# Projected row groups handed out one per step, and the row ramps computed by GpSimd

### Which function is being tuned?

```python
x = x + _L0_conv_ref(_gn(x), ...)        # 3x3 conv with weights made per image
x = x + _L1_conv_ref(_gn(x), ...)
...
om = lax.conv_general_dilated(x, w_off, (1, 1), [(1, 1), (1, 1)], dimension_numbers=dn) + b_off
dy, dx, m = (om[:, :9], om[:, 9:18], jax.nn.sigmoid(om[:, 18:]))
py = dy + row + ky
px = dx + column + kx
sampled = jax.vmap(_bilinear)(x, py, px) * m[:, None]
y = jnp.einsum('nckhw,ock->nohw', sampled, w.reshape(Cout, C, 9)) + b
...                                      # batch norm over n, h, w, then relu
```

### What does the change do?

Each step now makes a fixed list of groups (`z_made`): for the band b that comes next, group 1 at b = 0, groups 2 and 3 at b = 1, then 4, 5, 6 and 7, and at b = 6 group 0 of the next pair. The first group's copies are issued by SyncE right after the offset window, ahead of the other window copy. TensorE's wait for the turned result moves to group 5. The row ramps and their clamp go from VectorE to GpSimd, which reads the offsets from a copy (`dys`) that ScalarE makes.

```diff
--- before.py
+++ after.py
@@ -101,7 +101,7 @@
 SAMPLE_AT = {0: 0, 1: 1, 2: 2, 4: 3, 5: 4, 6: 5}
 SPREAD_AT = {1: 0, 2: 1, 3: 2, 4: 3, 7: 4}
 DIST_AT = {1: 0, 2: 1, 3: 2, 4: 3, 7: 4}
-ROW_CLAMP_AT, OFFSETS_AT, OFFSET_HIGH_AT, TURN_AT = 1, 5, 7, 6
+OFFSETS_AT, OFFSET_HIGH_AT, TURN_AT = 5, 7, 6
 Z_OUT_AT = (1, 4)
 RESIDUAL_AT = (0, 0, 1, 0, 0, 0, 0)
 NORM1_AT, A_HIGH_AT = 3, (4, 7)
@@ -115,6 +115,7 @@
 EARLY_CONV_TAPS = ((0,), (3,), (1,), (4, 6), (2,), (5,), (7,), (8,))
 CONV_TAPS = ((), (), (), (), (), (0, 3, 1), (4,), (6, 2, 5, 7, 8))
 Z_AT = (1, 3)
+Z_TURN = 5
 SLOTS = 8
 STATS1 = ((0, 5), (0, 6), (0, 7), (1, 1), (1, 3), (1, 5), (1, 6))
 NORM1 = {3: (3, 0), 6: (3, 1), 0: (2, 2), 1: (2, 3)}
@@ -134,6 +135,14 @@
 def z_need(b):
 
     return min(ZGROUPS, (BAND * b + BAND + 2) // ZG + 1)
+
+
+def z_made(g):
+
+    q, b = divmod(g, BANDS)
+    ahead = {0: (1,), 1: (2, 3), 2: (4,), 3: (5,), 4: (6,), 5: (7,), 6: (ZGROUPS,)}[b]
+    made = [(q + j // ZGROUPS, j % ZGROUPS) for j in ahead if q + j // ZGROUPS < PAIRS]
+    return [(0, 0)] + made if g == 0 else made
 
 
 def z_part(q, j):
@@ -237,6 +246,7 @@
         xw = sb("xw", [128, 2, TAPS, GPX])
         rel = sb("rel", [128, 4 * QUADS, TAPS, SPAN + 1])
         mask = sb("mask", [128, 4 * QUADS * TAPS])
+        dys = sb("dys", [128, 4 * QUADS * TAPS])
         wy = sb("wy", [128, 2, 4 * QUADS, TAPS, SPAN])
         far = sb("far", [128, PAIRS * BANDS + 2])
         farthest, too_far, ones, band_row = (sb(n, [128, 1]) for n in ("farthest", "too_far", "ones", "band_row"))
@@ -256,7 +266,7 @@
         names = ("first_ld const_ld x1_st y_st x2_st om_st zeroed zeroed_p setup_v "
                  "st1_v gn1_v gn1_pe gn1_a kern_pe kern_v cw_pe sig_a gate_v dw_hi dw_lo nrm1 a_hi a_lo "
                  "cv_pe res_v st2_v gn2_v gn2_pe gn2_a nrm2 b_hi b_lo "
-                 "off_pe om_v oh_a oh_lo z_pe z_a pt_pe rel_v mask_a far_v clamp_v tent_p wy_p "
+                 "off_pe om_v oh_a oh_lo z_pe z_a pt_pe rel_p mask_a far_v clamp_p tent_p wy_p "
                  "d_pe dist_a xw_a v_pe prod_v y_v yt_pe ysb_a sty_v bn_v bn_pe bn_a f_a f_v "
                  "most_v far_max far_pe general_v fx_ld x1_there "
 
@@ -297,10 +307,6 @@
 
         def gn2_bank(q):
             return Vs[1] if q == 0 else Cv
-
-        def z_groups(g):
-            b = g % BANDS
-            return range(z_need(b - 1) if b else 0, z_need(b))
 
         asp_mem = asp[0:PX2, :, :, :].rearrange("p i r w -> p (i r w)").bitcast(F32)
         dw_mem = dw[0:PX2, :, :, :, :].rearrange("p a i t n -> p (a i t n)").bitcast(F32)
@@ -425,6 +431,8 @@
 
             def spread_blocks(m, part):
                 at = ZG * (m % ZSLOTS)
+                if m >= 3:
+                    sp.wait_ge(z_ld[m % 2], z_landed(m - 2, m % 2))
                 if m >= ZSLOTS:
                     sp.wait_ge(s["v_pe"], UNITS * QUADS * (z_last_step(m - ZSLOTS) + 1))
                 for i in range(2):
@@ -447,6 +455,9 @@
                 n = BANDS * (q + 2) + b
                 if 0 <= BANDS * q + b + 3 < BANDS * PAIRS:
                     offset_window(BANDS * q + b + 3)
+                fresh = [] if g1 is None else z_made(g1)
+                for part in fresh[0:1]:
+                    projected(*part)
                 if 0 <= n + 1 < BANDS * PAIRS:
                     conv_window(n + 1)
                 if b == 0 and 3 <= q + 3 < PAIRS:
@@ -474,14 +485,11 @@
                             sp.dma_start(x1_d[q + 1, :, i, :, c, :].rearrange("r o n -> o r n"),
                                          xa[64 * i:64 * i + OWN, (q + 1) % 3, c * YROWS * W:(c + 1) * YROWS * W]
                                          .rearrange("o (r n) -> o r n", r=YRP)).then_inc(s["x1_st"], 16)
-                fresh = [] if g1 is None else list(z_groups(g1))
-                if fresh:
-                    projected(g1 // BANDS, fresh[0])
                 if g2 is not None:
                     sp.wait_ge(s["om_v"], g2 + 1)
                     sp.dma_start(om_d[g2], om[:, :, :].rearrange("p r w -> p (r w)")).then_inc(s["om_st"], 16)
-                for j in fresh[1:]:
-                    projected(g1 // BANDS, j)
+                for part in fresh[1:]:
+                    projected(*part)
 
             sp.wait_ge(s["x1_st"], 32 * YCH * PAIRS)
             sp.wait_ge(s["nrm2"], CHUNKS * PAIRS)
@@ -636,7 +644,7 @@
                 pe.wait_ge(s["b_lo"], 2 * CHUNKS * q + 2 * (j // 2 + 1))
                 if n:
                     pe.wait_ge(s["z_a"], n)
-                if q and j == z_need(2):
+                if q and j == Z_TURN:
                     pe.wait_ge(s["ysb_a"], 2 * q)
                 for r in range(ZG):
                     for part in range(2):
@@ -704,7 +712,7 @@
             def turn_result(q):
                 pe.wait_ge(s["y_v"], QUADS * BANDS * (q + 1))
 
-                pe.wait_ge(s["z_a"], ZGROUPS * (q + 1) + (z_need(2) if q + 1 < PAIRS else 0))
+                pe.wait_ge(s["z_a"], ZGROUPS * (q + 1) + (Z_TURN if q + 1 < PAIRS else 0))
                 for c in range(2 * YCH):
                     last = nc.tensor.transpose(Zp[0:PX2, 128 * c:128 * c + 128], y_of(q % 2, c), ident[:, :])
                 last.then_inc(s["yt_pe"], 1)
@@ -722,8 +730,8 @@
                         sample(q, b, SAMPLE_AT[h])
                     if g1 is not None:
                         if h in Z_AT:
-                            for j in z_groups(g1)[Z_AT.index(h):Z_AT.index(h) + 1]:
-                                project(g1 // BANDS, j)
+                            for part in z_made(g1)[Z_AT.index(h):Z_AT.index(h) + 1]:
+                                project(*part)
                     if g2 is not None:
                         for k in OFF_TAPS[h]:
                             offset_tap(g2, k)
@@ -882,7 +890,8 @@
                 act.wait_ge(s["pt_pe"], g + 1)
                 if g:
                     act.wait_ge(s["wy_p"], g)
-                f(mask[:, :].rearrange("p (a k) -> p a k", k=TAPS), turned()[:, :, 2 * TAPS:CH], ACT.Sigmoid)\
+                f(mask[:, :].rearrange("p (a k) -> p a k", k=TAPS), turned()[:, :, 2 * TAPS:CH], ACT.Sigmoid)
+                f(dys[:, :].rearrange("p (a k) -> p a k", k=TAPS), turned()[:, :, TAPS:2 * TAPS], ACT.Copy)\
                     .then_inc(s["mask_a"], 1)
 
             def column_distance(g, j):
@@ -927,8 +936,8 @@
                             column_distance(g1, DIST_AT[h])
                             column_tents(g1, DIST_AT[h])
                         if h in Z_OUT_AT:
-                            for j in z_groups(g1)[Z_OUT_AT.index(h):Z_OUT_AT.index(h) + 1]:
-                                projected(g1 // BANDS, j)
+                            for part in z_made(g1)[Z_OUT_AT.index(h):Z_OUT_AT.index(h) + 1]:
+                                projected(*part)
                     if h == 3:
                         if b == 0 and is_pair(q + 1):
                             gn2_sd(q + 1)
@@ -1110,21 +1119,10 @@
                     in1=ramp[:, :].rearrange("p (r w) -> p r w", w=BLK), op0=ALU.mult, op1=ALU.add)\
                     .then_inc(s["om_v"], 1)
 
-            def row_offsets(g):
-                dve.wait_ge(s["pt_pe"], g + 1)
+            def offset_reach(g):
                 dve.wait_ge(s["mask_a"], g + 1)
-                dy = turned()[:, :, TAPS:2 * TAPS]
-                if g:
-                    dve.wait_ge(s["tent_p"], g)
-                v.tensor_tensor(rel[:, :, :, :], dy.unsqueeze(3).broadcast_to([128, 4 * QUADS, TAPS, SPAN + 1]),
-                                rows[:, :].unsqueeze(1).unsqueeze(1).broadcast_to([128, 4 * QUADS, TAPS, SPAN + 1]), ALU.add)\
-                    .then_inc(s["rel_v"], 1)
                 v.tensor_reduce(far[:, g:g + 1], turned()[:, :, 0:2 * TAPS], AX.XY, ALU.max, apply_absolute_value=True)\
                     .then_inc(s["far_v"], 1)
-
-            def row_clamp(g):
-                dve.wait_ge(s["rel_v"], g + 1)
-                v.tensor_scalar(flat(rel), flat(rel), 0.0, 1.0, ALU.max, ALU.min).then_inc(s["clamp_v"], 1)
 
             def weigh(q, b, unit):
                 g = BANDS * q + b
@@ -1192,7 +1190,7 @@
                     setup()
                 before = (q + 2, b - 1) if b else (q + 1, BANDS - 1)
                 if g1 is not None:
-                    row_offsets(g1)
+                    offset_reach(g1)
                 for h in range(SLOTS):
                     if h == RESIDUAL_AT[b]:
                         if is_pair(before[0]):
@@ -1209,8 +1207,6 @@
                         gn1_dev(q + 3)
                     if h == 1 and b == 3 and is_pair(q + 3):
                         hidden(q + 3)
-                    if g1 is not None and h == ROW_CLAMP_AT:
-                        row_clamp(g1)
                     if is_pair(q) and SAMPLE_AT.get(h, 0) % UNITS == UNITS - 1:
                         total(q, b, SAMPLE_AT[h] // UNITS)
                     if (b, h) in STATS1 and 0 < q + 3 < PAIRS:
@@ -1381,14 +1377,19 @@
```

(11 more changed lines are left out.)

### What does the profiler show before the change?

One profiled execution on the slowest core, in us unless ns is written; L12 is line 12 of the kernel. 1 busy time (PEld: TensorE's weight loads), 2 busy tenths in 40 slices (PEclk: granted clock), 3 DMA queues, 4 the chain that ended last, 5 costly groups with the idle time before them and its releaser, 6 DMA issues. The chain is left out here.

```text
span 1720.7 us, 90384 instructions; the slowest of 8 cores (1693.1 to 1720.7 us)
## 1 busy us (share of the span) xinstructions
PE 1487.4 (86%) x39590; PEld 1120.9 (65%) x39590; DVE 1330.2 (77%) x2187; ACT 1256.5 (73%) x2168; POOL 788.5 (46%) x714
## 2 busy tenths in 40 slices
PE   3779989899898999899888998989898999987783
PEld 2347767667676767676666766767676766766662
DVE  6648877787778788887778887888888777877676
ACT  4378867787777878787777877778787867766653
POOL 8264544444444444544444454445445434433320
PEclk9889999999999999999999999999999999999896
DMA  5144343433434343343434334343433433443524
GB/s 160 39 114 124 105 111 104 124 88 98 126 100 121 100 133 95 107 119 93 120 102 129 87 107 127 97 120 104 135 91 102 128 87 92 110 113 96 139 62 130
DMA packets 145489, 186.55 MB, mean 108 GB/s; under 512 B 30908, under 2 KB 133820, under 8 KB 143040
## 3 DMA queue, kind: packets, MB, share of 16 engines
q1 hardware_dynamic: 145088, 180.68, 39.1%
HBM read 32.79 MB, written 49.60 MB: 48 GB/s over the span
## 5 line engine op out<-in xcount | busy, mean ns | idle before, releaser
L698 PE MATMUL Vs<-z,xw 128*28 128x160 f32 x16128 | 708.7, 311 | 120.7 <-DMA z<-zs 58.6
L698 PEld LDWEIGHTS Vs<-z,xw 128*28 128x28 f32 x16128 | 502.4, 110 | 217.4 <-issue 127.7
L1140 DVE TENSOR_TENSOR prod<-Vs,wy 128x480 f32<-128x480 f32 x672 | 430.1, 650 | 181.0 <-PE Vs L698 179.4
L894 ACT ACTIVATE dist<-Db 128x448 f32<-128x448 f32 (+1 forms) x560 | 281.0, 502 | 223.2 <-PE Db L672 220.5
L1152 DVE TENSOR_REDUCE yp<-prod 128x32 f32<-128x1440 f32 x224 | 370.3, 1653 | 7.7
L598 PE MATMUL Cv<-asp,dw 128*32 128x448 f16 x5040 | 347.8, 359 | 10.3 <-DVE xa L1075 4.1
L1369 POOL TENSOR_TENSOR bsp<-xn,bsp 64x896 f16<-64x896 f32 x128 | 239.0, 1867 | 181.2 <-ACT bsp L847 180.9
L902 ACT ACTIVATE xw<-dist 128x448 f32<-128x448 f32 (+1 forms) x560 | 302.7, 541 | 17.8
L1358 POOL TENSOR_TENSOR asp<-xn,asp 64x784 f16<-64x784 f32 x128 | 208.6, 1629 | 128.4 <-ACT asp L841 121.9
L1389 POOL TENSOR_TENSOR wy<-rel 128x360 f32<-128x360 f32 x112 | 88.4, 789 | 383.5 <-issue 319.5
L1379 POOL TENSOR_TENSOR oh<-om,oh 64x224 f16<-64x224 f32 x224 | 137.2, 612 | 192.6 <-ACT oh L870 179.0
(11 more groups left out here) (142 smaller groups left out, 1626.5 us busy)
## 6 DMA issues: line engine op xcount, KB each, us to landing
z<-zs SPq DMA_DIRECT2D x512, 63.0 KB, 2.4
bwin<-bsp SPq DMA_DIRECT2D x448, 66.0 KB, 2.1
awin<-asp SPq DMA_DIRECT2D x448, 58.0 KB, 2.0
xa<-in_x SPq DMA_DIRECT2D x16, 1568.0 KB, 8.7
x<-xn SPq DMA_DIRECT2D x64, 392.0 KB, 3.5
offsets<-om SPq DMA_DIRECT2D x112, 128.0 KB, 2.0
z<-zero SPq DMA_DIRECT2D x64, 63.0 KB, 2.2
z<-zs SPq DMA_DIRECT2D x100, 36.0 KB, 2.4
```

What stands on the lines that cost most here:

```text
L698: last = mm(dst.rearrange("p (g o k r) -> p g k r o", g=4, o=OWN, k=TROW)[:, :, k, :, :], xw[:, g % 2, m, BLK * r:BLK * r + BLK], z[:, :, ...
L894: f(dist[:, d % 3, :, :].rearrange("p a n -> p (a n)")[:, 0:n], Db[:, 0:n], ACT.Abs).then_inc(s["dist_a"], 1)
L1140: v.tensor_tensor(prod[:, n % 2, :, m * t:m * t + m].rearrange("p (g o) m -> p g o m", g=4), Vs[u % 4][:, 0:4 * OWN * m].rearrange("p (g o ...
```

### What were the times without the change?

| | before |
|---|---|
| time, median of 3 | 1729.32 us (1725.56 to 1820.87) |
| the profiled execution's own time | 1722.51 us |
| its span, slowest core | 1720.7 us |
| PE busy | 1487.4 us (86%) |
| DVE busy | 1330.2 us (77%) |
| ACT busy | 1256.5 us (73%) |
| POOL busy | 788.5 us (46%) |
| granted TensorE clock, core 2 | 0.953 |

### What was predicted before the run?

The prediction took TensorE, busy for 86% of the span, to set the pace. From 1729 us it took 85 for the projected-row waits and 10 for VectorE, gave back 10: 1644 us, range 1612 to 1690.

### Faster or slower?

Change in run time: +1.6%.

The changed kernel took 1756.22 us (median of 4 runs, 1754.52 to 1778.05) against 1728.66 us for the kernel before, measured beside it: a ratio of 1.0162, with a 95% interval of 1.0139 to 1.0185. The change made the kernel about 28 us slower. The run of 1778.05 us fell in a slower state of the chip; medians here are of all runs, and ratios leave such runs out.

What follows compares the result with a forecast made beforehand.

Steps and rivals of the forecast that it cites:

- The late second group: Start of a step's sampling: some 32 TensorE stalls of about 3 us, 95 us in all; 85 of 109.6 us taken as removed.
- All else given back: 10 us added back for ScalarE's offset copy (about 0.22 us a step) and waits that come up behind the old ones.
- VectorE relieved of two passes: VectorE loses 597 + 379 ns a step, 109 us busy; 10 us counted for earlier offsets and products.
- GpSimd's two added passes: Row ramps and clamp on 432 elements, about 1.9 us a step; GpSimd 46% busy, result needed only a step later.
- The way to the other side: GpSimd's passes run several times slower or slow VectorE's products; 1 us lost a step, about 1755 us; slower 0.03.

### Why was the prediction wrong?

The forecast was 1644 us with a range of 1612 to 1690, faster by over 2% at 0.87; measured were 1756.22 us.

**The main cause of the slowdown.** SyncE issues all transfers of a step from one in-order queue, and the change put the wait for the projected group's eviction, and the 4 to 12 copies that follow it, ahead of the load of the next image pair and of the store of the normalized rows. VectorE then waited 120.3 us for the load (26.5 before) and ScalarE 84.0 us for the store (2.2 before), and TensorE behind them 124.4 us where it had waited 10.6. With these two transfers put back ahead of the group, and nothing else undone, the kernel took 1631.64 us rather than 1756.22. SyncE's own waits for the eviction came to 240.0 us, 46.0 before. The Trainium skill (DMA: Bandwidth & Descriptors, Anatomy of one DMA — SWDGE (gpsimd) path), in a section on DMAs that GpSimd issues, says of DMA engines in general that "any semaphore wait happens on the issuing sequencer before dispatch". The trace agrees for SyncE.

**The late second group costs some 95 us, of which 85 go.** Right in mechanism, and about right in size. TensorE's waits before the sampling fell from 109.6 to 14.6 us, so 95 us of waits went. Those with no named releaser fell from 51.0 to 13.9 us, so most of them were waits for the projected rows too. In time, the new list of groups was worth 89 us: with it and the GpSimd part, but the copies issued in their old place, the kernel took 1625.35 us, and with the GpSimd part alone 1714.45. The forecast gave part of the credit to the earlier issue, which wasn't needed. It also had that issue ahead of both window copies, but the offset window stays first, and it took a step for 12 to 13 us, where the loads of the kernel before lie 14.4 us per step apart. No term of the sum hangs on these two.

**All else given back: 10 us.** This is the step that failed. The 10 us were to cover ScalarE's added copy and all waits that come up behind the old ones. The copy was small, as forecast: 225 ns (median). The waits were not: the forecast priced what the moved copies gain, and not what they push back. From a mark near the step's start to the load it was 3.9 us before and 7.6 us after (medians of 13 pairs, 10.0 us at most), and VectorE came to wait for it 7.5 us after that mark rather than 12.0. In the step read, the store had 12 more copies ahead of it, while ScalarE wanted its buffer. TensorE's two waits behind them grew by 113.8 us (124.4 - 10.6), and the time that came back with the order of the two transfers was 125 us (1756.22 - 1631.64). Put in the place of the 10, the sum 1729 - 85 - 10 + 125 is 1759 us. The other two terms held, so the miss lies in this one.

**VectorE relieved of two passes: 10 us.** About right. With this part alone the kernel took 1714.45 us against 1727.79, 13 us less (6 to 17 by the interval). With the passes back on VectorE the changed kernel took 1768.85 us, some 13 more.

**GpSimd's two added passes take 1.9 us a step and harm nothing.** Right, with the size a little high. The groups of the kernel after: count, busy us, mean ns, idle before.

```profile
L1138 DVE TENSOR_TENSOR prod<-Vs,wy 128x480 f32<-128x480 f32 x672 | 428.6, 649 | 229.2 <-PE Vs L706 227.0
...
L1383 POOL TENSOR_TENSOR rel<-dys,rows 128x432 f32<-128x432 f32 x112 | 105.4, 941 | 22.7 <-ACT dys L894 15.6
...
L1386 POOL TENSOR_SCALAR rel<-rel 128x432 f32<-128x432 f32 x112 | 74.6, 666 | 9.8
```

The add took 941 ns and the clamp 666 ns, 1.6 us together, where VectorE had taken 597 and 379 ns. The clamp's median was 547 ns, as some instances took up to 1075. VectorE's add read the bank `Ob`, GpSimd's the copy of it. VectorE's products kept their pace beside them: 649 ns, as against 650. The Trainium skill (GPSIMD Engine Reference, Engine selection) has two-input elementwise work on GpSimd at about twice VectorE's time. The add here came out better than that, at 1.58 times. The clamp, with one input, took 1.76 times VectorE's mean.

**The way to the other side, at about 1755 us.** The number lies within 2 us of the measured one by chance. It had GpSimd's passes slow each step, and with them on VectorE again the changed kernel was slower, not faster.

### What carries over to other kernels?

When a transfer with a wait moves forward in an in-order queue, list every transfer that it passes, and for each the slot in which its consumer, or the next writer of its buffer, stands ready; the wait and the issue time of the moved copies are added to all of them. Try a new distribution of work alone before its earlier issue: here the distribution, issued in the old place, took 89 us off, and no run with an earlier issue was faster. And a transfer whose own wait is already met (here the image load) belongs ahead of one that must still wait for this step's work.

### What did the runs show of the hardware?

A stall costs TensorE clock besides its own length: the granted clock was 0.79 over the 24 us with the load's stall and 0.67 over 12 us with the store's, against 1.00 ahead of each. Over the whole kernel the same 39590 matmuls took 1495.4 us of busy time at die clocks of 0.946 and 0.943, and 1454.0 us at 0.973 and 0.975, so 41 of the 127 us between the two spans (1754.0 and 1626.8) lie in TensorE's own busy time.

Issue time on SyncE's queue adds up: eight z copies took 5.73 us, and sixteen copies of three kinds 11.9 us with the gaps between them, about 0.7 us each. A step of this kernel takes 14.9 us on average (84 steps between the loads at 136.40 and 1387.11 us).
